# First x on ScalarE, w1's split ahead of it, and the lead's first products by halves between the row tiles

**Trace summary.** The page is one execution under the profiler, slowest core; times in us unless marked ns, Lnnn a source line. Parts: engine busy times, 40 slices in busy tenths (PEclk is TensorE's granted clock), DMA queues, the critical chain, the costliest instruction groups (busy, mean ns, idle before and its releaser), DMA issues.

```text
span 82.5 us, 1306 instructions
## 1 busy us (share of the span) xinstructions
PE 77.5 (94%) x443; PEld 62.4 (76%) x443; DVE 58.8 (71%) x186; ACT 35.6 (43%) x76; POOL 21.2 (26%) x28
## 2 busy tenths in 40 slices
PE   5969999999999999999999999999999999999950
PEld 5957877866897669759877678769877688599940
DVE  0098997999899879963899769806994099169040
ACT  6016498818900496609002695336004861190000
POOL 2042528238920650060002530320003300600000
PEclk9999999999999999999999999999999999999999
DMA  1879991000000000030000000030000000300003
GB/s 31 271 254 373 397 407 83 0 4 8 0 0 0 0 0 0 0 127 12 0 0 0 0 0 0 0 127 0 0 4 8 0 0 0 127 0 0 0 0 127
DMA packets 1446, 4.87 MB, mean 59 GB/s; under 512 B 160, under 2 KB 416, under 8 KB 1312
## 3 DMA queue, kind: packets, MB, share of 16 engines
q1 hardware_dynamic: 1296, 4.34, 14.1%
q10 hardware_dynamic: 144, 0.45, 1.8%
HBM read 3.75 MB, written 1.05 MB: 58 GB/s over the span
## 4 chain that ended last, share of the span: by engine, by line
PE 88%; DMA 4%; DVE 3%; DVEq 1%; issue 0%
PE ps_hid L672 8%; PE ps_hid L674 8%; PE ps_hid L673 8%; PE ps_y L729 8%; PE ps_y L731 7%; PE ps_y L730 7%; PE ps_hid L702 4%; DMA first_in<-in_first 4%; PE ps_b L782 3%; PE ps_a L782 3%; PE ps_b L820 2%; PE ps_t L834 2%; PE ps_a L816 2%; PE ps_t L831 2%; PE ps_t L763 2%; PE ps_hid L691 1%
## 5 line engine op out<-in xcount | busy, mean ns | idle before, releaser
L450 DVE SCALAR_TENSOR_TENSOR hid_lo<-ps_hid,unit_rest,hid_hi 128x512 fp32r<-128x512 f32 x32 | 22.5, 744 | 11.1 <-ACT hid_hi L366 11.1
L366 ACT ACTIVATE hid_hi<-ps_hid 128x512 fp32r<-128x512 f32 x32 | 16.5, 609 | 6.3 <-PE ps_hid L702 6.3
L672 PE MATMUL ps_hid<-xT_hi,w_hi 128*128 128x512 f32 x28 | 11.5, 411 | 0.0
L674 PE MATMUL ps_hid<-xT_hi,w_lo 128*128 128x512 f32 x28 | 11.1, 395 | 0.0
L673 PE MATMUL ps_hid<-xT_lo,w_hi 128*128 128x512 f32 x28 | 11.0, 394 | 0.0
L729 PE MATMUL ps_y<-hid_hi,w_hi 128*128 128x512 f32 x24 | 10.3, 429 | 0.0
L731 PE MATMUL ps_y<-hid_lo,w_hi 128*128 128x512 f32 x24 | 9.5, 396 | 0.0
L730 PE MATMUL ps_y<-hid_hi,w_lo 128*128 128x512 f32 x24 | 9.5, 394 | 0.0
L318 POOL TENSOR_TENSOR sc_lo<-sc,sc_hi 128x512 fp32r<-128x512 f32 x4 | 5.2, 1290 | 13.9 <-ACT sc_hi L393 13.9
L388 ACT ACTIVATE route<-ps_t 128x512 fp32r<-128x512 f32 x3 | 1.8, 600 | 14.3 <-PE ps_t L794 14.3
L295 POOL TENSOR_TENSOR rstd<-var_eps,minus_half 128x4 f32<-128x4 f32 x3 | 3.0, 1011 | 14.3 <-DVE var_eps L465 14.3
(11 more groups left out here) (147 smaller groups left out, 165.6 us busy)
## 6 DMA issues: line engine op xcount, KB each, us to landing
x_byT<-in_xT SPq DMA_DIRECT2D x1, 1024.0 KB, 10.2
later<-in_later SPq DMA_DIRECT2D x1, 896.0 KB, 8.0
weights<-in_weights SPq DMA_DIRECT2D x1, 768.0 KB, 6.2
outT_d<-outT SPq DMA_DIRECT2D x3, 256.0 KB, 2.3
first_in<-in_first SPq DMA_DIRECT2D x1, 529.5 KB, 3.2
second<-in_second ACTq DMA_DIRECT2D x1, 440.5 KB, 4.1
outT_d<-outT SPq DMA_DIRECT2D x2, 128.0 KB, 1.9
```

Of the source, the lines that this page charges most:

```text
L366: act.activation(hid_hi[:, b, :], hid_bank(k), ACT.Relu).then_inc(hid_hi_ready, 1)
L450: dve.scalar_tensor_tensor(hid_lo[:, b, :], hid_bank(k), unit_rest[:, b, 0:1].bitcast(F32), hid_hi[:, b, :].bitcast(F32), ALU.max, ALU.sub ...
L672: pe.matmul(acc, w1_hi[:, w], cols(xT_hi, g), start=True, stop=False)
L674: pe.matmul(acc, w1_lo[:, w], cols(xT_hi, g), start=False, stop=False)
```

**Starting point.**

- median of 3 runs: 84.36 us (84.33 to 84.36)
- profiled execution, own time: 84.31 us
- its span: 82.5 us
- PE busy: 77.5 us (94%)
- DVE busy: 58.8 us (71%)
- ACT busy: 35.6 us (43%)
- POOL busy: 21.2 us (26%)
- granted TensorE clock: 1.00

**Reference program.**

```python
xn = layernorm(x)                                    # x: 8 x 256 x 128
qkv = xn @ W_qkv.T + b_qkv; q, k, v = split(qkv)
att = (q @ k.T / sqrt(128) * M) @ v                  # M: causal decay 0.99**(i-j)
logits = xn @ router_w.T + router_b                  # 32 experts
e = argmax(logits)                                   # one expert per token
y = relu(relu(xn @ w1[e] + b1[e]) @ w2[e] + b2[e])   # 128 -> 32 -> 128
out = x + att + y
```

**Patch.** On ScalarE the split of w1's first four blocks (w1_hi) stands ahead of the two reads of x's first half, and ScalarE, not VectorE, makes the plain copy of x's second half, just ahead of its high half. On TensorE the four w1_hi x_hi products are done by halves of 256 tokens: rows of tiles 0 and 1, products of the first half, rows of tiles 2 and 3, products of the second half. The products no longer wait for lean_b, whose product is written into ps_b and not into a bank of the lead. The rest of w1 and w2 come in two transfers with a semaphore each; ScalarE waits for w2's after the keys and the route.

```diff
@@ -38,6 +38,8 @@
 BR = 2 * E
 HT = NT // 2
 
+W1_REST = (NB - QUAD) * P
+
 W1_ENDS = (QUAD, QUAD + 2, NB)
 W2_ENDS = (QUAD, NB)
 
...
@@ -249,7 +251,7 @@
 
         xk_first = [ps_t[:, 0:GT // 2], ps_y[:, 0:GT // 2]]
 
-        set_up, set_up_late = ps_hid[QUAD - 1], ps_hid[QUAD - 2]
+        set_up, set_up_late = ps_hid[QUAD - 1], ps_b
 
         def hid_bank(k):
 
...
@@ -274,7 +276,8 @@
             sp.dma_start(first_in[:], first_d).then_inc(first_landed, 16)
 
             sp.wait_ge(first_landed, 16)
-            sp.dma_start(weights[:], weights_d).then_inc(weights_in, 16)
+            sp.dma_start(weights[:, 0:W1_REST], weights_d[:, 0:W1_REST]).then_inc(w1_rest_in, 16)
+            sp.dma_start(weights[:, W1_REST:], weights_d[:, W1_REST:]).then_inc(w2_in, 16)
             sp.dma_start(later[:], later_d).then_inc(later_in, 16)
             sp.dma_start(x_byT[:], xT_d).then_inc(xT_in, 16)
             for n in range(last):
...
@@ -401,25 +404,26 @@
             act.activation(row_w[:, D + E:VW], set_up[:, S_W:S_U], ACT.Copy).then_inc(roww_ready, 1)
             act.activation(u_col[:], set_up[:, S_U:S_U + 1], ACT.Copy).then_inc(u_ready, 1)
             act.activation(g_hi[:], set_up[:, 0:D], ACT.Copy).then_inc(g_hi_ready, 1)
-
+            act.wait_ge(second_landed, 16)
+            w1_early, w1_rest = slice(0, W1_ENDS[0] * P), slice(W1_ENDS[0] * P, E * H)
+            act.activation(w1_hi[:, w1_early], w1_cols(w1_early), ACT.Copy).then_inc(w1_hi_ready, 1)
             act.wait_ge(xT_mm, 1)
             act.activation(xT[0][:, 0:HT, :], xk_first[0], ACT.Copy).then_inc(xT_ready, 1)
             act.activation(xT_hi[:, first(0)], xk_first[0], ACT.Copy).then_inc(xT_hi_ready, 1)
-            act.wait_ge(second_landed, 16)
-            w1_early, w1_rest = slice(0, W1_ENDS[0] * P), slice(W1_ENDS[0] * P, E * H)
-            act.activation(w1_hi[:, w1_early], w1_cols(w1_early), ACT.Copy).then_inc(w1_hi_ready, 1)
-            act.wait_ge(xT_late_ready, 1)
-            act.activation(xT_hi[:, first(1)], xk_first[1], ACT.Copy).then_inc(xT_hi_ready, 1)
             act.wait_ge(setup_mm, 2)
             act.activation(lean_b[:], set_up_late[:, 0:1], ACT.Copy).then_inc(rowb_ready, 1)
+            act.wait_ge(xT_mm, 2)
+            act.activation(xT[0][:, HT:, :], xk_first[1], ACT.Copy).then_inc(xT_late_ready, 1)
+            act.activation(xT_hi[:, first(1)], xk_first[1], ACT.Copy).then_inc(xT_hi_ready, 1)
             act.activation(b1_hi[:], second[:, L_B1:L_UNIT], ACT.Copy).then_inc(b1_ready, 1)
             act.activation(unit_hi[:], second[:, L_UNIT:L_W], ACT.Copy).then_inc(b1_ready, 1)
             act.activation(b2_parts[:], second[:, L_B2:L_B1], ACT.Copy).then_inc(b2_hi_ready, 1)
-            act.wait_ge(weights_in, 16)
+            act.wait_ge(w1_rest_in, 16)
             act.activation(w1_hi[:, w1_rest], w1_cols(w1_rest), ACT.Copy).then_inc(w1_hi_ready, 1)
             act.wait_ge(u_ready, 1)
             evacuate_keys(0)
             evacuate_route(0)
+            act.wait_ge(w2_in, 16)
             w2_early, w2_late = slice(0, W2_ENDS[0] * D), slice(W2_ENDS[0] * D, NB * D)
             act.activation(w2_hi[:, w2_early], w2_cols(w2_early), ACT.Copy).then_inc(w2_hi_ready, 1)
             for g in range(NG):
...
@@ -592,8 +596,6 @@
             dve.tensor_copy(ident_bf[:], first_in[:, A_ID:A_Q]).then_inc(ident_ready, 1)
             dve.wait_ge(g_hi_ready, 1)
             dve.tensor_tensor(g_lo[:], set_up[:, 0:D], g_hi[:].bitcast(F32), ALU.subtract).then_inc(g_lo_ready, 1)
-            dve.wait_ge(xT_mm, 2)
-            dve.tensor_copy(xT[0][:, HT:, :], xk_first[1]).then_inc(xT_late_ready, 1)
             split_x_first(0)
             dve.wait_ge(second_landed, 16)
             top_logits(0, 0)
...
@@ -673,22 +675,27 @@
                 pe.matmul(acc, w1_hi[:, w], cols(xT_lo, g), start=False, stop=False)
                 pe.matmul(acc, w1_lo[:, w], cols(xT_hi, g), start=False, stop=False)
 
+            lead = [(ps_hid[b], slice(b * P, (b + 1) * P)) for b in range(QUAD)]
+
+            def lead_high(h):
+
+
+                wait(pe, xT_hi_ready, h + 1)
+                if h == 0:
+                    wait(pe, g_lo_ready, 1)
+                for acc, w in lead:
+                    pe.matmul(acc[:, first(h)], w1_hi[:, w], xT_hi[:, first(h)], start=h == 0, stop=False)
+
             def lead_hidden():
 
-                lead = [(ps_hid[b][:], slice(b * P, (b + 1) * P)) for b in range(QUAD)]
-
-                wait(pe, rowb_ready, 1)
-                wait(pe, g_lo_ready, 1)
-                for acc, w in lead:
-                    pe.matmul(acc, w1_hi[:, w], cols(xT_hi, 0), start=True, stop=False)
                 key_products(0)
                 for acc, w in lead:
-                    pe.matmul(acc, w1_hi[:, w], cols(xT_lo, 0), start=False, stop=False)
+                    pe.matmul(acc[:], w1_hi[:, w], cols(xT_lo, 0), start=False, stop=False)
                 pe.wait_ge(ident_ready, 1)
                 spread_route(0)
                 wait(pe, w1_lo_ready, 1)
                 for acc, w in lead:
-                    pe.matmul(acc, w1_lo[:, w], cols(xT_hi, 0), start=False, stop=False)
+                    pe.matmul(acc[:], w1_lo[:, w], cols(xT_hi, 0), start=False, stop=False)
 
             def quad_gates(g, q):
 
...
@@ -769,6 +776,22 @@
                     part = pe.transpose(xk_first[h][:, t * P:(t + 1) * P], xn[:, h * HT + t, :], ident)
                 part.then_inc(xT_mm, 1)
 
+            def row_tile(n, t):
+                bank = (ps_a, ps_b)[t // 2]
+                return pe.matmul(bank[:, (t % 2) * SEQ:(t % 2) * SEQ + VW], xT[n % 2][:, t, :], row_w,
+                                 start=True, stop=True)
+
+            def first_rows(h):
+
+                if h == 0:
+                    wait(pe, xT_ready, 1)
+                else:
+
+                    wait(pe, xT_late_ready, 1)
+                for t in range(h * HT, (h + 1) * HT):
+                    part = row_tile(0, t)
+                part.then_inc(rows_mm, 1)
+
             def row_products(n):
 
 
...
@@ -776,11 +799,7 @@
                     wait(pe, sc_ready, 1)
                 wait(pe, xT_ready, n + 1)
                 for t in range(NT):
-                    if n == 0 and t == HT:
-                        wait(pe, xT_late_ready, 1)
-                    bank = (ps_a, ps_b)[t // 2]
-                    part = pe.matmul(bank[:, (t % 2) * SEQ:(t % 2) * SEQ + VW], xT[n % 2][:, t, :], row_w,
-                                     start=True, stop=True)
+                    part = row_tile(n, t)
                     if t % 2 == 1:
                         part.then_inc(rows_mm, 1)
 
...
@@ -850,8 +869,10 @@
             pe.matmul(set_up_late[:, 0:1], ones[:], bqk[:], start=True, stop=True).then_inc(setup_mm, 1)
             keep_warm(1)
             transpose_first(1)
-            pe.wait_ge(roww_ready, 1)
-            row_products(0)
+            first_rows(0)
+            lead_high(0)
+            first_rows(1)
+            lead_high(1)
             lead_hidden()
             quad_gates(0, 0)
             for g in range(NG):
```

More of the change, by code:

```diff
@@ L106, in build @@
         second = sb("second", [P, L_W])
-        weights = sb("weights", [P, (NB - QUAD) * P + NB * D])
+        weights = sb("weights", [P, W1_REST + NB * D])
         later = sb("later", [P, SEQ + TOK - GT])
@@ L182, in build @@
         first_landed, later_in, xT_in = [sem(name) for name in ("first_landed", "later_in", "xT_in")]
-        second_landed, weights_in = [sem(name) for name in ("second_landed", "weights_in")]
+        second_landed, w1_rest_in, w2_in = [sem(name) for name in ("second_landed", "w1_rest_in", "w2_in")]
         out_stored = sem("out_stored")
@@ L233, in w2_cols @@
         def w2_cols(w):
-            return weights[:, (NB - QUAD) * P + w.start:(NB - QUAD) * P + w.stop]
+            return weights[:, W1_REST + w.start:W1_REST + w.stop]
         def half(t, h):
```

**Forecast.** TensorE was taken to bound the kernel. Filled holes of 0.14 and 0.12 us stood against second rows and onehot about 0.4 us late, leaving 0.1 us on the gates: 84.36 + 0.1 = 84.46 us, range 84.2 to 84.75.

**Outcome.** Change in run time: +1.2%.

The changed kernel is slower: the ratio of its time to that of the kernel before is 1.0119, 95% interval 1.0092 to 1.0146. The medians of 11 runs each are 85.56 us (84.6 to 86.9) and 84.38 us (84.3 to 84.54). Three of the eleven runs, at 86.8 to 86.9 us with a mean clock of 0.98, are left out of the ratio, though not of the median. The forecast was 84.46 us, in a range from 84.2 to 84.75.

A forecast was written before the change was run, and what follows sets the result against it.

The forecast's parts named there:

- What bounds the kernel: TensorE, running without a wait from 8.17 us until 13 us; a shift of the gates at 12.70 shifts all that follows.
- ScalarE's w1 split ahead of x: On ScalarE, the 0.63 us split goes before x's first copy, which starts some 0.1 us late.
- The second rows behind the products: On TensorE, second rows wait behind 0.46 us of w1_hi products and end about 0.4 us later, as do logits and onehot.
- 0.36 us of slack: Before the spread: VectorE's onehot ends at 11.03 us and TensorE reads it only at 11.39.
- The keys and the transfers: Separate w1 and w2 transfers bring w1's rest split forward, and the keys at most 0.1 us; they are not waited for.
- The strongest rival: Second rows slip only 0.2 us, onehot stays within slack, TensorE keeps its gains: 84.2 us; faster by over 0.2% given 0.20.

**Why the prediction was wrong.**

**The main cause.** The change was forecast to cost 0.1 us and cost about 1.2 per cent, some 1.0 us. Most of that comes from an instruction that the change never touches: a VectorE tile of xn took 1.41 us in place of 0.34, because GpSimd's low half of w1 (w1_lo, 1.26 us) ran beside it. ScalarE's split of w1's high half (w1_hi), put ahead of the copies of x, releases that GpSimd instruction at 7.09 us and not at 8.15. With a wait that keeps GpSimd behind VectorE's xn tiles, and everything else of the change in place, the kernel took 84.73 us, 1.0013 of the kernel before (0.9996 to 1.003), against 1.0119 for the change as made: 0.0106 x 84.4 = 0.9 us of loss gone. With that one ScalarE move made alone in the kernel before, the ratio was 1.0112 (1.003 to 1.0195), and its two runs in which the clock stayed up took 85.23 and 85.28 us against 84.51 us, some 1.009.

The starts of three TensorE stages, counted from the start of the first rstd on GpSimd in each profile, show where the time goes (us). The spread is the products that carry the one-hot matrix (onehot), the gates follow it, and the first score product is the first to need the bank that the values v are read from:

| kernel | spread | gates | first score product |
|---|---|---|---|
| before | 6.26 | 7.57 | 8.00 |
| the change | 7.37 | 8.66 | 9.59 |
| the change, w1_lo after xn | 6.29 | 7.58 | 8.51 |
| the same, keyT_lo after b2's low half | 6.30 | 7.59 | 8.02 |
| the same, rows together | 6.24 | 7.56 | 7.99 |

Two collisions of GpSimd with VectorE are in it. The first is w1_lo beside the xn tile. The second is keyT_lo, the low half of the keys, beside the low half of b2 (b_parts). The last two rows of the table have neither.

The Trainium skill, "SBUF — State Buffer", section "Who interferes with whom", states that GpSimd and VectorE share a pair of SBUF ports, that tensor_scalar in a two-port mode, or a VectorE instruction with two SBUF inputs beside a GpSimd instruction that reads SBUF, contends for it, and that the loser "fully blocks". The traces agree on which instructions are held: xn (a tensor_scalar from SBUF) grew by 1.07 us, b_parts (two SBUF inputs) by 0.57 us, xT_lo (one input in PSUM) by 0.01 (0.42 us beside w1_lo, 0.41 once w1_lo had ended), and GpSimd's w1_lo not at all (1.26 against 1.28). No view shows whether xn ran in a two-port mode, and which of the two is the loser can't be read from the recorded starts alone: xn's held tile starts at 7.02 us in them and w1_lo at 7.09, which is less apart than the 0.09 us by which the records of neighbouring xn tiles overlap (the tile ahead ended at 7.11).

**What bounds the kernel.** The prediction said that TensorE bounds it from 8.17 us on and that a shift of the gates shifts all that follows. That held: counted from the first rstd the gates came 1.09 us late and the span grew by 1.4 us; what the gates don't explain, some 0.3 us, is the size of what the later wait for v cost (0.29 us, below).

**ScalarE's w1 split ahead of x.** The prediction priced it as 0.1 us of ScalarE time, by asking when ScalarE would be free for x's first copy. This is the step that failed. The copy itself was fine: it started at 6.99 us against 6.89 before, which is 1.77 and 1.76 us after the first rstd, so even the 0.1 us didn't come. What was not asked is who waits for w1_hi, and so the sum had nothing for it. GpSimd did, idle until 8.15 us in the kernel before, and its earlier release is not free when it lands on VectorE's xn tiles, on which TensorE's second transposes wait. The term put at nothing was worth some 0.9 us.

**The second rows behind the products.** The prediction had the second rows and onehot about 0.4 us late, used up against 0.36 us of slack, and 0.1 us on the gates. With both collisions removed, onehot was 0.28 us later for the halves between the rows than for the rows together, the spread 0.06 and the gates 0.03, and the times were 84.44 and 84.35 us. The mechanism was right, and the slip of onehot was taken too large: 0.28 us for 0.4. The slack was taken too large as well. Where TensorE was through with the x_lo products before onehot was done, the spread started 0.15 us after onehot's end (11.39 to 11.54 us with w1_lo behind xn, 12.44 to 12.59 in the change as made), and the prediction had some 0.05. So only 0.21 of the 0.36 us could be used. The two errors work against each other, and it is partly luck that so small a cost on the gates comes near the forecast 0.1.

**The keys and the transfers.** Both were said to be off the path. The transfers were, as far as the keys show: with the rows together and w1's rest early, keyT started 5.57 us after the first rstd, against 5.60 before. The keys were not, for a reason that the prediction did not look for. With w1_lo behind xn, the halves on TensorE brought the high half of the keys to an end 6.42 us after the first rstd (6.65 before), and the gate table to 6.48 (6.24 before). GpSimd's keyT_lo, which waits for both, so moved forward, from 6.78 to 6.57 us, and b2's low half on VectorE moved back, from 6.35 to 6.60: they met. In the change as made they met in the same way, at 12.86 and 12.89 us. b2's low half took 0.85 us and not 0.28, the values came late, and TensorE stood 0.43 us for them. With keyT_lo held behind b2's low half that wait was gone, and the kernel took 84.44 us in place of 84.73, 0.29 us less. The new order thus did cost something, by a second collision and not by the late spread that was forecast.

**The strongest rival.** The prediction's rival was a gain, 84.2 us, if the rows slipped only 0.2 us and onehot stayed within its slack. The slip came close to that: with w1_lo behind xn, onehot ended 6.14 us after the first rstd against 5.90, 0.24 us later. The gain didn't come: with both collisions out, the gates start within 0.02 us of where they did. The key products started 0.22 us earlier (4.40 us after the first rstd against 4.62, with w1_lo behind xn), and the spread 0.03 us later. A slip of 0.24 us is more than the 0.21 us of slack, so what TensorE gained ahead of the spread is given back while the spread waits for onehot.

**What stays open.** One of the eleven runs of the change took 84.6 us, where most took 85.4 to 85.7. No trace of that run exists. It is near the 84.73 us of the kernel with w1_lo behind xn, but whether w1_lo missed the xn tile there isn't known. The clock isn't settled either. A mean clock of 0.98 or less was seen in 5 of the 15 runs of the two kernels whose profiles show the held xn tile (the change, and the w1_hi move alone), and in none of 55 runs of kernels without it (25 of the kernel before and 30 of the three kernels with w1_lo behind xn), where it was 0.993 or more. In the one of the five that was profiled, the clock fell in the hole that the held tile left on TensorE (0.81 from 7.4 to 8.0 us, 0.50 after it). So the held tile probably costs more in some runs than its own length: the change took 86.8 to 86.9 us in its three such runs, where most of the others took 85.4 to 85.7. Why the clock fell in some runs and not in others isn't shown.

**What to carry to other kernels.**

When an input of an instruction is made earlier, follow the release to every engine that waits for it, and lay what starts there over what runs beside it, above all GpSimd over VectorE instructions that read and write SBUF only. A pair of instructions that hold each other up needs an order kept by a wait, not by luck of timing: here one wait of GpSimd recovered 0.9 us. A step that fills a small hole on the bounding engine gives nothing if the chain beside it moves back by as much as its slack. Slack is counted from the end of one instruction to the earliest start of the next, and that start is not at once: here it was 0.15 us from onehot to the spread.

**What the runs showed of the hardware that was not expected.**

- A VectorE tensor_scalar from SBUF to SBUF, 128x128 in f32, was held from its usual 0.34 us to 1.41 us by one GpSimd tensor_tensor of 1.26 us, which itself lost nothing. By the records it had started first (7.02 us, GpSimd's 7.09). The records of neighbouring VectorE tiles overlap by 0.09 us (the tile ahead ended at 7.11), so recorded starts that lie this close don't tell which of the two will be held. With the w1_hi move alone GpSimd's record starts first (6.56 us, the held tile near 6.9), and the tile took 1.28 us.
- After a hole on TensorE of 0.70 us, one run came back at a granted clock of 0.50 for over 2 us, while the change's own profiled run, with a hole of 0.98 us, kept 1.00 throughout. The two differ in what TensorE did before: it had stood 0.91 us ahead of the transposes at 6.22 us in the first, and 0.30 us ahead of those at 6.36 us in the second. With w1_lo behind xn it stood 1.02 us ahead of them, had no second hole, and kept 1.00. That two holes close together are what lowers the clock is not shown by one run of each.
